# Transposes of two groups moved one group ahead in a per-sample matrix product

### What does this kernel compute?

```python
def _L0_cond_ref(x, cat_ids, W, b):
    selected_W = W[cat_ids]
    selected_b = b[cat_ids]
    out = jnp.einsum('bsd,bdh->bsh', x, selected_W) + selected_b[:, None, :]
    return out
x = x + _L0_cond_ref(x, itok_B_0_63, L0_cond_W, L0_cond_b)
```

### What was edited?

The transposes of groups 12 and 14 are issued directly behind those of groups 11 and 13, in the turns of groups 10 and 12; the turns of groups 11 and 13 then have no transposes. The rows of group 12 are loaded after weight load 47 in place of 48, those of group 14 after 53 in place of 55.

```diff
--- before.py
+++ after.py
@@ -39,9 +39,11 @@
 
 
 
-X_AFTER_LOAD = {3: 13, 4: 19, 5: 25, 6: 31, 7: 33, 8: 37, 9: 40, 10: 43, 11: 46, 12: 48, 13: 51, 14: 55, 15: 60}
+X_AFTER_LOAD = {3: 13, 4: 19, 5: 25, 6: 31, 7: 33, 8: 37, 9: 40, 10: 43, 11: 46, 12: 47, 13: 51, 14: 53, 15: 60}
 STORE_AFTER_LOAD = {0: 37, 1: 40, 2: 43, 3: 46, 4: 48, 5: 51, 6: 59}
 POOL_GROUPS = 11
+
+TRANSPOSED_TOGETHER = (12, 14)
 
 
 def build_cond_residual(nc, x, cat, weights, bias, out):
@@ -550,17 +552,19 @@
 
                 slot = g % XT_SLOTS
 
-                def transpose_next():
-
-                    pe.wait_ge(x_loaded[g + 1], 16)
+                def transpose(later):
+
+                    pe.wait_ge(x_loaded[later], 16)
                     for k in range(K):
-                        if g + 1 >= XT_SLOTS:
-
-                            pe.wait_ge(xT_ready, K * (g + 1 - XT_SLOTS) + k + 1)
-                        transpose_half(g + 1, k)
-
-                if g < GROUPS - 1:
-                    transpose_next()
+                        if later >= XT_SLOTS:
+
+                            pe.wait_ge(xT_ready, K * (later - XT_SLOTS) + k + 1)
+                        transpose_half(later, k)
+
+                if g < GROUPS - 1 and g + 1 not in TRANSPOSED_TOGETHER:
+                    transpose(g + 1)
+                if g + 2 in TRANSPOSED_TOGETHER:
+                    transpose(g + 2)
 
                 pe.wait_ge(xT_ready, K * (g + 1))
                 if g == 0:
```

### What does the profiler show before the change?

The page is one execution under the profiler, slowest core; times in us unless marked ns, Lnnn a source line. Parts: engine busy times, 40 slices in busy tenths (PEclk is TensorE's granted clock), DMA queues, the critical chain, the costliest instruction groups (busy, mean ns, idle before and its releaser), DMA issues.

```text
span 97.1 us, 3027 instructions
## 1 busy us (share of the span) xinstructions
PE 85.9 (88%) x788; PEld 57.8 (60%) x788; DVE 53.8 (55%) x130; ACT 55.3 (57%) x98; POOL 34.6 (36%) x65
## 2 busy tenths in 40 slices
PE   0319969999999699999999999999999999999980
PEld 0107736666766375666766676757575767676640
DVE  2792407648255376739293657575566555464840
ACT  1403195592447464977758653976766768585500
POOL 5400000000000039999895655786307560000000
DMA  0999999999999999999999999999997899995363
GB/s 13 240 373 350 347 351 348 349 345 347 347 348 349 347 348 361 346 346 322 397 361 402 371 402 373 395 392 361 386 370 263 203 372 351 354 338 174 121 203 108
DMA packets 19970, 31.25 MB, mean 322 GB/s; under 512 B 1521, under 2 KB 15986, under 8 KB 19954
## 3 DMA queue, kind: packets, MB, share of 16 engines
q0 software_dynamic: 4640, 16.26, 46.6%
q1 hardware_dynamic: 13602, 13.18, 42.3%
q10 hardware_dynamic: 1712, 1.64, 5.7%
HBM read 25.30 MB, written 8.39 MB: 347 GB/s over the span
## 4 chain that ended last, share of the span: by engine, by line
PE 62%; ACT 1%; DVE 0%; issue 0%; ACTq 0%; SPq 0%
PE mm_ps L594 42%; PE xt_ps L505 12%; PE mm_ps L580 7%; PE xt_ps L594 2%; ACT w_slot L335 1%; DVE rows L475 0%; PE xt_ps L580 0%; ACTq L335 0%; SPq L206 0%
## 5 line engine op out<-in xcount | busy, mean ns | idle before, releaser
L594 PE MATMUL mm_ps<-w_slot,xT 128*64 128x256 f32 x496 | 57.2, 380 | 2.0 <-ACT w_slot L335 1.9
L335 ACT COPY w_slot<-w_all 128x512 f32 x64 | 38.4, 619 | 28.7 <-POOLq L206 8.8
L594 PEld LDWEIGHTS mm_ps<-w_slot,xT 128*64 128x64 f32 x496 | 34.5, 137 | 18.8 <-issue 1.9
L475 DVE TENSOR_TENSOR rows<-mm_ps,rows 128x512 f32<-128x512 f32 (+1 forms) x32 | 21.5, 673 | 24.8 <-PE mm_ps L594 24.5
L335 DVE COPY w_slot<-w_all 128x512 f32 x64 | 27.4, 458 | 7.6 <-SPq L206 3.9
L190 POOL DMA_DIRECT2D w_all<-in_L_cond_W x32 | 16.4, 515 | 37.7 <-DMA w_all<-in_L_cond_W 31.8
L505 PE MATMUL xt_ps<-ident,rows 128*128 128x128 f32 x128 | 18.8, 293 | 2.1 <-DMA rows<-in_x 2.1
L347 ACT COPY xT<-xt_ps 128x512 f32<-128x512 f32 x32 | 17.1, 584 | 5.3 <-PE xt_ps L505 5.3
L505 PEld LDWEIGHTS xt_ps<-ident,rows 128*128 128x128 f32 x128 | 14.8, 149 | 7.8 <-issue 5.2
L580 PE MATMUL mm_ps<-bias_parts,is_sample 96*64 96x256 bf16 x124 | 9.9, 278 | 0.0
L213 POOL DMA_DIRECT2D rows<-in_x x9 | 7.7, 853 | 4.9 <-DMA out<-rows 3.9
(11 more groups left out here) (53 smaller groups left out, 12.5 us busy)
## 6 DMA issues: line engine op xcount, KB each, us to landing
w_all<-in_L_cond_W POOLq DMA_DIRECT2D x32, 256.0 KB
w_all<-in_L_cond_W SPq DMA_DIRECT2D x29, 256.0 KB, 5.7
out<-rows POOLq DMA_DIRECT2D x11, 512.0 KB, 7.5
rows<-in_x POOLq DMA_DIRECT2D x9, 512.0 KB, 6.9
rows<-in_x SPq DMA_DIRECT2D x6, 512.0 KB, 6.7
out<-rows SPq DMA_DIRECT2D x8, 256.0 KB, 4.5
w_all<-in_L_cond_W ACTq DMA_DIRECT2D x3, 256.0 KB, 5.3
rows<-in_x ACTq DMA_DIRECT2D x1, 512.0 KB, 4.5
```

The costliest lines, as they stand in the source:

```text
L335: copy(w_slot[:, PAIR * p + half, :, :].rearrange("p k h -> p (k h)"), w_all[:, bass.ds(c, 1), :, :].rearrange("p c k h -> p (c k h)")).th ...
L475: V.tensor_tensor(to, sums, to, ALU.add).then_inc(sums_added, 1)
L594: last = T.matmul(to[HALF * half:HALF * (half + 1), :], xT[:, slot, k, j, :], w_slot[:, j, k, :], start=False, stop=(k == K - 1), skip_gro ...
```

### What were the times without the change?

| what | value |
| --- | --- |
| median of 3 runs | 99.44 us (99.01 to 99.58) |
| profiled execution, own time | 99.07 us |
| its span in the profile | 97.1 us |
| TensorE matmul busy (PE) | 85.9 us, 88% |
| ScalarE busy (ACT) | 55.3 us, 57% |
| VectorE busy (DVE) | 53.8 us, 55% |
| GpSimd busy (POOL) | 34.6 us, 36% |
| HBM traffic | 347 GB/s over the span |
| chain that ended last | PE 62% |

### Did it help?

Faster: a run takes 0.55% less time than it did.

| | before | after |
| --- | --- | --- |
| median of 20 runs each | 99.44 us (98.88 to 100.48) | 98.86 us (98.44 to 100.06) |
| ratio | 1 | 0.9945, 95% interval 0.9925 to 0.9965 |
| span of the profiled execution | 97.1 us | 97.0 us |
| granted clock over it | 1.0 | 0.998 |

The kernel became faster by 0.55%, 0.58 us between the medians. The two profiled spans differ by 0.1 us only, so the gain has to be found by stretches. This is TensorE's timeline in the kernel after (columns: start us, length us, engine, line, operation, tiles, count); it answers to the earlier trace rows.

What follows compares the result with a forecast made beforehand. The prediction took TensorE to bound the kernel where the change acts. From 99.44 us it took 0.56 for two saved entries and exits and added 0.1 for data, about 98.98; it said 99.0 us, range 98.6 to 99.6.

Steps and rivals of the forecast that it cites:

- TensorE sets the pace there: Where the change acts, TensorE's matmuls follow without a wait, groups starting 5.04 us apart, so time saved comes off the end.
- The copies of ScalarE and VectorE: In the iterations that become shorter, the copies of ScalarE and VectorE were claimed to keep slack.
- The price of a visit: Entering and leaving each block of eight transposes was put at 0.28 us; joining two pairs saves 0.56 us.
- The reason given for it: The extra time per block was put down to going between products on a 64-column tile and transposes on a 128-column tile.
- The data: Loads of rows for groups 12 and 14 stand against the gain; 0.1 us was added to the sum.
- a wait for group 12's rows: Group 12's transposes would start at about 66.14 us, rows landing between 65.8 and 66.4: a wait of 0 to 0.3 us.
- Group 14's rows: Issued at 69.44 us and landed 5.6 us later, at 75.0, ahead of a need near 76.
- The way to a slower kernel: Late weight load for group 10's first pair and late rows stop TensorE about 1.3 us, giving 100.2 us; slower by over 0.5%: 0.14.

### Why was the prediction right: two changes of tile saved, and no new wait?

**The main cause.** The change makes the kernel 0.58 us faster between the medians (99.44 to 98.86 us, ratio 0.9945, 0.9925 to 0.9965, or 0.35 to 0.75 us), because TensorE goes twice less often from its products, which use 64-column tiles of the array, to the transposes, which use all 128 columns, and back. Each such visit costs 0.27 us that no instruction accounts for. The four turns with the two joined pairs took 20.14 us and take 19.62, which is 0.52 us less or 0.26 us for each visit saved, and the whole stretch from the products of group 9 to the first of group 15 shrank from 29.07 to 28.55 us.

**TensorE sets the pace there.** The prediction held that TensorE runs without a wait from turn to turn, so that what it saves comes off the end. It did: no wait appears on it after 40 us in either trace, and the order of TensorE alone, with the loads left in their old places, gave 99.04 us against 99.40 (ratio 0.9968, 0.9939 to 0.9996) and 28.54 us for the stretch. The copies of ScalarE and VectorE kept up, as the prediction assumed: the turns left without transposes took 3.89 us, as long as the last turn of the kernel before.

**The price of a visit.** It was forecast at 0.28 us, as the difference between turns with and without transposes (5.04 - 3.89) less eight transposes at their pace (0.87), and each joined pair saved 0.26 us: a visit to eight transposes costs 0.27 us, the one visit to sixteen that replaces two of them 0.29. That the price is one of visits was inference then and is shown now: with the block of eight transposes cut in two visits in five turns, each of these turns took 0.30 us more, and the kernel 1.67% more (1.16% to 2.19%). It is no cost of the turn as such, and the moved loads do not make the gain.

**The reason given for it.** The prediction named the change between the tiles of 64 and of 128 columns. Transposing by plain products on 64-column tiles left no extra time at the edges of the block (32 instructions at 0.055 us fill its 1.75 us), and the same plain products on 128 columns brought 0.31 us of it back. So it is the width, and neither the operands nor the transposes' mode. The Trainium skill, TensorEngine Tiling (Array Packing), Key Properties, states that changing the tiling mode drains TensorE; the traces agree, with 0.27 to 0.31 us for going there and back. Drain is the page's word; the traces show that no weights are loaded ahead of the change. The first weights of a 128-column block are loaded only as its first matmul starts, where those of the block on 64-column tiles were loaded 0.21 us ahead.

**The data.** This is the step of the sum that missed, by a little: 0.1 us was set down for a wait for group 12's rows, and none was seen. The transfer behaved as forecast: with one weight load less in front of it, it took 6.4 us from issue to landing where it had taken 7.1 (6.4 again with the loads alone moved, 7.0 to 7.2 in the four traces of other kernels with the old order). But both ends of the race shift with the execution. Here the store that holds the slot released it at 59.88 us, not 59.32, and TensorE too was 0.45 us later, so the rows came at 66.3 against a need at 66.6. Leaving the wait out, the sum would have been 99.44 - 0.56 = 98.88, and 98.86 was measured; that they agree so closely is in part luck, as the interval leaves 0.35 to 0.75 us for the gain. Group 14's rows were forecast to land at 75.0; they went out 0.5 us earlier than before, at 68.92, but took 7.4 us in place of 5.6 and landed at 76.3. The prediction had taken the old 5.6 us for the moved load too, and the rows came 1.3 us later than it said. They were still some 0.1 us ahead of their transposes, so that no wait followed there was luck.

**The way to a slower kernel.** It was that the weight load put behind group 12's rows would come too late. The price set on it, a stop of 1.3 us, was worked out from no row. The weight load went out at 60.68 us, behind the rows at 59.88, and the products of groups 10 and 11 still followed their biases without a wait.

**What the moved loads are worth.** With the loads alone moved the kernel took 99.34 us against 99.40 (ratio 1.0017, 0.9988 to 1.0045), so by themselves they do nothing. No gain in the landing shows either. Group 12's rows landed at 66.3 and 66.2 us in the two traces with moved loads and at 65.8 to 66.6 in four with the old places (that of the block cut in two is left out, as it ran a microsecond late as a whole): the shorter transfer was offset by an issue at 59.9 and 59.8 us, where it had been at 58.6 to 59.6. Group 14's landed later, at 76.3 and 75.9 against 75.0 to 75.8. With TensorE's order alone changed, both groups' rows were in time, group 14's by 1.0 us. Whether the moved loads help the new order in other executions is open: with them the ratio was 0.9945, without them 0.9968, and the intervals overlap.

### What carries over to other kernels?

Where TensorE is the bottleneck, compare a turn with and without a kind of work against that work at its own pace: the remainder is the price of the visit, and joining visits saves it with no work removed. Before moving such a block earlier, compare the landing of its data with its new start in the same trace, since the span of one execution can hide half a microsecond either way. Read the effect from a stretch that begins behind the noise, here the products of group 9.

### What did the runs show of the hardware?

At full granted clock (1.0), a change from 64-column tiles to 128-column work and back cost 0.27 us with eight f32 transposes between, 0.29 with sixteen, 0.30 for an added visit of four, and 0.31 with plain products. Across it no weights were loaded ahead; on tiles of one width they were, by 0.21 us. Between the f32 products and the bf16 bias products, both on 64-column tiles, there was no such price: biases started 3.45 us behind the first of 32 instructions at 0.108 us each.

A plain f32 product runs as two matmul instructions in the rows (16 for eight written), and each costs as much as one f32 transpose of the same shape: 0.112 us against 0.109 on 128x128. On 64-column tiles the instructions start two at a time, every 0.11 us, so the pace is 0.055 us, and the plain way took 1.75 us for a group where the transposes with their edges took 5.04 - 3.89 = 1.15. I had not expected that; it made a test meant to save 1.4 us cost 2.9.
